# Selective scan of a two-layer network on eight cores: the gate one scan later, the sums of y paused and caught up, six buffers for products and six for decays

**Profile.** How to read it: one execution, slowest core, us unless ns; L and a number is a source line. 1 busy time by engine, 2 the same in 40 slices (tenths; PEclk the granted TensorE clock), 3 DMA queues, 4 the chain that set the end, 5 groups by cost and what they waited for, 6 DMA issues and landing times.

```text
span 2943.5 us, 43006 instructions; the slowest of 8 cores (2929.2 to 2943.5 us)
## 1 busy us (share of the span) xinstructions
PE 2221.8 (75%) x12946; PEld 1121.8 (38%) x12946; DVE 2086.4 (71%) x1932; ACT 1547.4 (53%) x2161; POOL 1446.6 (49%) x749
## 2 busy tenths in 40 slices
PE   4867776778999999993677767777677776766656
PEld 1333333334344444442334434344344443433322
DVE  4656656557344444446499999899998999999865
ACT  2456556545211111112567777577766767666465
POOL 2000100000023225210498898889988898899723
PEclk8988878789999999996889988898799987888878
DMA  8334451061357666634155564633546564543631
GB/s 172 35 29 40 36 48 22 1 101 47 55 90 100 93 94 93 94 83 129 50 125 126 116 153 97 159 127 114 158 113 149 120 126 128 127 125 121 206 113 79
DMA packets 209718, 293.75 MB, mean 100 GB/s; under 512 B 73284, under 2 KB 94186, under 8 KB 209046
## 3 DMA queue, kind: packets, MB, share of 16 engines
q1 hardware_dynamic: 107330, 216.79, 26.9%
q0 software_dynamic: 101760, 74.00, 19.7%
q10 hardware_dynamic: 404, 0.21, 0.0%
HBM read 330.10 MB, written 38.80 MB: 125 GB/s over the span
## 4 chain that ended last, share of the span: by engine, by line
PE 36%; DVE 24%; issue 18%; ACT 12%; POOL 5%; DMA 3%; DVEq 1%; ACTq 0%; POOLq 0%; SPq 0%
DVE H L1882 8%; POOL PR L1403 5%; DVE HX L1882 4%; PE PS L605 4%; PE PS L1104 4%; PE PS L1107 4%; PE PS L1162 4%; PE PS L1150 4%; PE PS L1122 3%; ACT DA L1775 3%; DMA CRS<-bc_rows 2%; PE PS L1509 2%; PE PS L1518 2%; PE PS L1567 1%; PE PS L447 1%
## 5 line engine op out<-in xcount | busy, mean ns | idle before, releaser
L1403 POOL TENSOR_TENSOR PR<-H,CRS 128x1024 bf16<-128x1024 bf16 x342 | 748.3, 2247 | 79.2 <-DVE H L1882 45.7
L1567 PE MATMUL PS<-DG,UT 128*128 128x128 bf16 x4096 | 362.6, 240 | 315.3 <-DVE H L1882 209.2
L1775 ACT ACTIVATE DA<-DT,ACOL 128x1024 bf16<-128x1024 bf16 x512 | 564.7, 1143 | 17.2 <-DVE H L1882 11.9
L1567 PEld LDWEIGHTS PS<-DG,UT 128*128 128x128 bf16 x4096 | 287.4, 107 | 535.0 <-issue 503.8
L1882 DVE TENSOR_TENSOR_SCAN H<-DA,ZEROB,PS 128x1024 bf16<-128x1024 bf16 x170 | 388.5, 2328 | 20.8 <-ACT CARRY L1780 9.7
L1882 DVE TENSOR_TENSOR_SCAN H<-DA,CARRY,PS 128x1024 bf16<-128x1024 bf16 x172 | 392.0, 2326 | 12.0 <-ACT DA L1775 6.0
L1403 POOL TENSOR_TENSOR PR<-HX,CRS 128x1024 bf16<-128x1024 bf16 x170 | 373.6, 2242 | 41.5 <-DVE HX L1882 23.2
L1588 PE MATMUL PS<-PR,EYEB 128*128 128x512 bf16 x1024 | 354.6, 433 | 22.1 <-POOL PR L1403 22.1
L1197 DVE SCALAR_TENSOR_TENSOR X<-PS,X 128x1024 f32<-128x1024 f32 x160 | 195.5, 1222 | 194.5 <-PE PS L1162 180.9
L1509 PE MATMUL PS<-HLN,WIN 128*128 128x512 bf16 x1024 | 253.0, 393 | 0.0
L585 POOL DMA_DIRECT2D WHD<-L_attn_Wq x8 | 7.9, 992 | 430.5 <-PE PS L605 381.7
(11 more groups left out here) (254 smaller groups left out, 3677.4 us busy)
## 6 DMA issues: line engine op xcount, KB each, us to landing
CRS<-bc_rows SPq DMA_DIRECT2D x512, 256.0 KB, 4.3
WEA<-L_ffn_w POOLq DMA_DIRECT2D x8, 2048.0 KB, 18.6
WEB<-L_ffn_w POOLq DMA_DIRECT2D x8, 2048.0 KB, 18.3
WIN<-wmsc SPq DMA_DIRECT2D x64, 256.0 KB, 5.3
WS<-L_ffn_sw POOLq DMA_DIRECT2D x24, 512.0 KB, 7.3
X<-x_in SPq DMA_DIRECT2D x8, 1024.0 KB, 15.7
wmsc<-L_attn_m_Win POOLq DMA_DIRECT2D x32, 256.0 KB, 15.7
RKD<-L_ffn_rhs SPq DMA_DIRECT2D x16, 512.0 KB, 4.9
```

What stands on the lines that cost most here:

```text
L1403: g.tensor_mul(PR[m % 4][:], H[m % NH][:], CRS[m % NCR][:]).then_inc(pr_g, 1)
L1567: mm = t.matmul(P2[m % 2][:, tt * 128:(tt + 1) * 128], UT[u % 2][:, tt * 128:(tt + 1) * 128], DG[:, n * L + tt * 128:n * L + (tt + 1) * 12 ...
L1775: s.activation(DA[m % NA][:], DT[u % 2][:], AF.Exp, scale=ACOL[c // 2][:, dt * N + n:dt * N + n + 1]).then_inc(da_ok, 1)
```

**Starting point.**

| what | us |
|---|---|
| median of 3 runs | 2944.59 (2944.38 to 2949.14) |
| profiled execution, its own time | 2945.08 |
| its span on the slowest core (core 2) | 2943.5 |
| spans of the 8 cores | 2929.2 to 2943.5 |
| TensorE busy (matmuls) over the span | 2221.8 (75%) |
| VectorE busy | 2086.4 (71%) |
| ScalarE busy | 1547.4 (53%) |
| GpSimd busy | 1446.6 (49%) |
| scan stage, 1452 to 2785: VectorE busy | 1252.98 of 1333 |
| scan stage: GpSimd busy | 1192.80 |
| scan stage: TensorE busy | 973.10 |
| scan stage: ScalarE busy | 916.83 |

**Reference program.**

```python
def _mamba(h, Win, Wconv, bconv, Wx, Wdt, bdt, Alog, Dp, Wout):
    x, z = jnp.split(h @ Win, 2, axis=-1)
    x = silu(causal_conv4(x, Wconv) + bconv)           # cut: the four taps
    dbc = x @ Wx
    dt = softplus(dbc[..., :32] @ Wdt + bdt)
    Bm, Cm = dbc[..., 32:48], dbc[..., 48:]
    dA  = exp(dt[..., None] * -exp(Alog))
    dBx = dt[..., None] * Bm[:, :, None, :] * x[..., None]
    h_t = dA_t * h_{t-1} + dBx_t                       # cut: the scan over t
    y_t = einsum('bdn,bn->bd', h_t, C_t)
    return ((y + Dp * x) * silu(z)) @ Wout
```

**Patch.** The gate of step u - 1 stands behind scan 4 of step u, not behind scan 3. TensorE issues no sum at n = 3 and n = 4 of a step and two each at n = 5 and n = 6 (except in the first step). PR has six buffers instead of four, two of them in the region of X, and DA has six instead of eight; the product waits for the sum six products earlier instead of four.

```diff
-        NA = 8
+        NA = 6
+        NP = 6
...
+        PX = [A.tile(f"PX{i}", L, BF16) for i in range(2)]
...
-        PR = [A.tile(f"PR{i}", L, BF16) for i in range(4)]
+        PR = [A.tile(f"PR{i}", L, BF16) for i in range(4)] + PX
...
-                if m >= 4:
-                    g.wait_ge(y_mm, m - 3)
-                g.tensor_mul(PR[m % 4][:], H[m % NH][:], CRS[m % NCR][:]).then_inc(pr_g, 1)
+                if m >= NP:
+                    g.wait_ge(y_mm, m - NP + 1)
+                g.tensor_mul(PR[m % NP][:], H[m % NH][:], CRS[m % NCR][:]).then_inc(pr_g, 1)
...
-                    mm = t.matmul(YP[:, half * QC:(half + 1) * QC], EYEB[:], PR[m % 4][:, half * QC:(half + 1) * QC],
+                    mm = t.matmul(YP[:, half * QC:(half + 1) * QC], EYEB[:], PR[m % NP][:, half * QC:(half + 1) * QC],
...
+            def sums(u, n):
+                if u == 0 or n >= 7:
+                    return range(max(n - 3, -N * u), n - 2)
+                return ((-3,), (-2,), (-1,), (), (), (0, 1), (2, 3))[n]
...
-                if m >= 3:
-                    y_sum(m - 3)
+                for k in sums(u, n):
+                    y_sum(N * u + k)
...
-                if n == 3 and u >= 1:
+                if n == 4 and u >= 1:
                     gate(u - 1)
```

**Forecast.** VectorE was taken to set the pace in the scans, the other engines keeping up except at a few places. 2944.6 + 38 lost in convolution steps - 11 gained = 2972 us, range 2954 to 2986.

**After the run.** The kernel now needs 2.4% more time.

The changed kernel takes 3029.68 us in the median of its five runs. Two of these, at 3210 us, ran with the granted clock of one die near 0.78 instead of 0.88, and the comparison with the kernel before leaves such runs out on both sides. It gives a ratio of 1.024 with a 95% interval of 1.0199 to 1.0282. That is some 70 us (0.024 x 2944.6) slower. The profiled execution took 3011.72 us, its span on the slowest core is 3010.1 us: 66.6 us more than the 2943.5 of before.

The account below looks back on a forecast made before the run.

Parts of the forecast that it names:

- Main cause: Twelve steps with convolutions: five scans, not six, cover the chain from gate to decay 10; 2.27 us more idle per step.
- The place of the idle time: In front of scan 10, which already lost 2.0 us per convolution step to its late decay; the added idle falls there.
- The loss in the twelve steps: Steps where `pre` holds, with convolutions: 3.2 us lost per step before scan 10, 12 x 3.2 = 38 us.
- a longer chain: Gate to decay 10: skip term and two sums before the second convolution, two sums before the rates; 0.9 us per step.
- The gain: At the gate: one scan hides up to 2.27 us of each sum wait, about 10 us; product places perhaps 1; 11 together.
- more places: Product buffers: more of them take short GpSimd waits away, worth perhaps 1 us, as GpSimd mostly follows the scans.
- The sizes: Six decay places on ScalarE cost little: in two of four chunks carries already hold it to six scans ahead.
- The way to the other side: TensorE's order behind the injections paces the chain: scan 10 waits 2.0 us, only 10 us gained, 2934 us; faster 0.07.

**Why the prediction was right in direction and wrong in size.**

The forecast was 2972 us, within 2954 to 2986, and slower with a chance of 0.87. The kernel got slower by 2.4%, about 70 us, two and a half times the 27 us forecast.

**Main cause, forecast and confirmed.** ScalarE takes silu of z only after the gate has read the one buffer ZT, and in twelve steps a chain of two convolutions, two silus, rates, softplus and table loads runs from there to decay 10. With the gate one scan later one scan fewer covers the chain. Moving the gate alone cost 1.26% (1.08 to 1.44). Giving silu of z a second buffer, so that it no longer follows the gate, brought the changed kernel from 1.024 down to 1.0043, while the same buffer in the kernel before changed nothing (0.9996).

**The place of the idle time, forecast in front of scan 10: elsewhere.** The forecast put the added idle time where scan 10 waits for its decay. That wait stayed at 1.98 us in the mean, before and after. The waits for the injections of scans 7 and 8 grew instead, from nothing to 2.57 us and from 0.37 to 1.54, as these injections stand on TensorE behind the convolutions. The sum for a step does not depend on where the wait lies, so this alone did not spoil the number.

**The loss in the twelve steps, forecast at 38 us: somewhat too small.** The forecast said 2.27 us for the scan that no longer covers plus 0.9 us for a longer chain. Measured from the gate's end to scan 10 in one such step: 15.87 us before, 17.58 after, so the chain grew by 1.7, not 0.9. The forecast took the first convolution at its old 1.89 us. In the changed kernel TensorE idles 3.11 us in front of it, the granted clock falls to 0.52, and it takes 3.54 us. The twelve steps lost 43.4 us in the mean of the eight cores.

The Trainium skill (TensorE: Matmul & The Clock Gate, section Back-to-back issue gap) gives N / 1.2 ns between matmuls of N columns on a cold clock, the one at 1.2 GHz, which is 427 ns for 512 columns. The trace agrees: the weight loads in that convolution are 0.43 us apart.

**The gain, forecast at 11 us with no loss outside the twelve steps: this is the step that failed.** The forecast expected the gate to stop waiting for the last sums and booked about 10 us for it and 1 us for more places. Those waits did go (17.8 us before, none after), but no time came of it. With the gate moved alone, the 19 stretches between gates that hold no convolutions came out 1.9 us longer, as the scans in them waited 25.0 us for injections from TensorE instead of 12.1. In the whole change these stretches got 20.0 us longer, with 32.0 us of such waits. That is 31 us of the 38 or so by which the forecast fell short; 5 us are the twelve steps. The forecast took TensorE to keep up in the steps without convolutions. In one of them it waits 3.0 us for z at the rates, then runs the skip term and two sums at half clock between the injections for scans 7 and 8, and scan 8 starts 1.2 us late. The forecast saw the bunched sums only as part of the chain, not as work in front of an injection that has one scan's time. With the gate put back and the sums still paused and bunched the kernel was 0.64% (0.41 to 0.88) slower than before, about 19 us, and the 19 stretches were 12.3 us longer. With the gate later and silu of z freed they were only 2.6 us longer, so most of the loss there needs the wait for z.

**The sizes, forecast as next to nothing: right.** Six places for products and six for decays alone gave 0.9992 (0.9982 to 1.0002). More places for products gained nothing either.

**The way to the other side, that TensorE's order and not the gate paces the chain: refuted in its time, half true in its mechanism.** It asked for a scan 10 that waits 2.0 us as before, and for 2934 us. The wait was as it said. But moving the gate alone made the kernel slower, 2985.76 us, so the gate's place does set the chain's start. TensorE's order decides in front of which scan the lost time shows: with the convolution and the rates moved behind the injection for scan 7 the time stayed at 3012.23 us, the wait in front of scan 7 was gone, and that in front of scan 8 grew from 1.54 to 3.89 us.

What stays open: how much of the loss is the clock alone. It is not the main part. With the gate alone moved the convolutions of the scans ran at full clock (45.6 us in all on the slowest core, 45.4 before, 64.8 in the changed kernel), and the twelve stretches still lost 33.7 of the 43.4 us. But there the skip term in front of the convolution was at half clock in 3 of the 12 steps on the core where the stretches sum to 514.5 us, and in 8 on the one with 524.1. By an estimate from these two cores that is some 2 us for each such step, or about 10 of the 33.7 us. No run kept TensorE busy in the pause.

**What to carry to other kernels.**

Before an operation is moved later, list who waits for the buffer it reads, and not only for what it writes: here the gate's input ZT carried the cost, and a second buffer for it gave back four fifths. A pause in a stream of small sums was not free here (0.64% with the gate in its old place), as the sums come back in front of an injection that has one scan's time. A wait that is taken away is not yet time gained: the gate's waits went, and the scans waited for TensorE instead. A wait that moves from one scan to another when the order is changed is the sign of a chain elsewhere.

**What the runs showed of the hardware.**

The granted clock fell after short idle times. With two buffers for silu of z TensorE had idled 0.90 us and 0.94 us around an injection of 0.61, and its next eight matmuls took 3.49 us instead of 1.89, at a granted clock of 0.53. A wait of 1.45 us in front of the rates, in a step without convolutions of the same kernel, was followed by matmuls at full clock (1.03 us for the skip term, granted clock 1.00). The idle time alone did not tell which of the two came.

In all these kernels a scan right behind another starts 2.24 to 2.27 us after it though one is listed with 2.33 us: the listed durations overlap, so a chain is better added up from start times.
